# A two-layer graph-attention and expert kernel: the stretch between the two layers in another order, and the low weight parts of the first units made by VectorE instead of GpSimd

## What was changed

Units take other raw buffers (`RAW_OF`: units 3 to 8 had 0, 1, 3, 4, 2, 0 and now have 0, 2, 3, 4, 5, 1). VectorE makes all `up_lo`, and `dn_lo` from unit 5 on; `up_low(1)` and `up_low(2)` stand later than before, the latter inside `second_norm`. GpSimd makes `dn_lo` of units 0 to 4, the last ahead of the power in the second norm. ScalarE copies the last `hidT` ahead of unit 3, and casts `dn_hi` of unit 4 and `up_hi` of unit 3 ahead of the copies of `x2T`. The elu adds its part above zero first. `xn_lows` stands behind `one_hot`; `gather` runs its high parts first; fewer idle matmuls (`keep_running`) stand around `count_places`.

```diff
@@ -73,8 +73,8 @@
 HR = 3
 LAG = 2
 AHEAD = 8
-RAW_CYCLE = (3, 4, 2, 0, 1, 5)
-RAW_OF = (0, 1, 2, 0, 1) + tuple(RAW_CYCLE[u % RAW] for u in range(UN - 5))
+RAW_CYCLE = (0, 2, 3, 4, 5, 1)
+RAW_OF = (0, 1, 2) + tuple(RAW_CYCLE[u % RAW] for u in range(UN - 3))
 RAW_USE = [RAW_OF[:u + 1].count(RAW_OF[u]) for u in range(UN)]
 RAW_BEFORE = [max((v for v in range(u) if RAW_OF[v] == RAW_OF[u]), default=None) for u in range(UN)]
 
@@ -83,7 +83,9 @@
 PAIRS = UN // UPP
 PPE = UPE // UPP
 SPLIT_AT = {q - (3 if q < PAIRS // 3 else 2): (UPP * q, UPP * q + 1) for q in range(AHEAD // UPP, PAIRS)}
-ON_POOL = (6, 7)
+LOWS_AT = {q - 2: (UPP * q, UPP * q + 1) for q in range(AHEAD // UPP, PAIRS)}
+DN_ON_POOL = 5
+UP_FIRST = 4
 UPR1, DNR1 = 4, 6
 OHT_RING = 3
 EPG = 2
...
@@ -428,18 +430,14 @@
 
         def up_there(eng, u):
 
-            by_pool = sum(v in ON_POOL for v in range(u + 1))
-            if u in ON_POOL:
-                eng.wait_ge(up_lo_pool, by_pool)
-            else:
-                eng.wait_ge(up_lo_ok, u + 1 - by_pool)
+            eng.wait_ge(up_lo_ok, u + 1)
 
         def down_there(eng, u):
 
-            if u < AHEAD:
+            if u < DN_ON_POOL:
                 eng.wait_ge(dn_lo_ok, u + 1)
             else:
-                eng.wait_ge(dn_lo_dve, u + 1 - AHEAD)
+                eng.wait_ge(dn_lo_dve, u + 1 - DN_ON_POOL)
 
         def rows_bank(n):
 
@@ -673,27 +671,35 @@
                 dve.wait_ge(comb, n + 6)
                 divide(g, a, hs)
 
-            def split_lo(u):
+            def up_low(u):
 
                 dve.wait_ge(up_hi_ok, u + 1)
                 uh, ul, dh, dl = places(u)
                 nc.vector.tensor_tensor(ul, raw_at(u)[:, 0:WUP], uh.bitcast(F32), ALU.subtract).then_inc(up_lo_ok, 1)
-                if u >= AHEAD:
-                    dve.wait_ge(dn_hi_ok, u + 1)
-                    nc.vector.tensor_tensor(dl, raw_at(u)[:, WUP:], dh.bitcast(F32), ALU.subtract).then_inc(dn_lo_dve, 1)
-
-            def x2(k):
+
+            def down_low(u):
+
+                dve.wait_ge(dn_hi_ok, u + 1)
+                uh, ul, dh, dl = places(u)
+                nc.vector.tensor_tensor(dl, raw_at(u)[:, WUP:], dh.bitcast(F32), ALU.subtract).then_inc(dn_lo_dve, 1)
+
+            def x2():
 
                 dve.wait_ge(less_one, 1)
-                dve.wait_ge(ez_ok, k + 1)
-                nc.vector.scalar_tensor_tensor(ez[:, k, :], ez[:, k, :], 1.0, acc[:, k, :], ALU.min, ALU.add).then_inc(x2_ok, 1)
-                dve.wait_ge(x2_ok, 2 * k + 1)
-                nc.vector.scalar_tensor_tensor(acc[:, k, :], bank[2 + k][:], 0.0, ez[:, k, :], ALU.max, ALU.add).then_inc(x2_ok, 1)
+                for k in range(RT):
+                    dve.wait_ge(proj_ready, k + 1)
+                    nc.vector.scalar_tensor_tensor(acc[:, k, :], bank[2 + k][:], 0.0, acc[:, k, :],
+                                                   ALU.max, ALU.add).then_inc(above_ok, 1)
+                for k in range(RT):
+                    dve.wait_ge(ez_ok, k + 1)
+                    dve.wait_ge(above_ok, k + 1)
+                    nc.vector.scalar_tensor_tensor(acc[:, k, :], ez[:, k, :], 1.0, acc[:, k, :],
+                                                   ALU.min, ALU.add).then_inc(x2_ok, 1)
 
             def second_norm():
 
-                dve.wait_ge(x2_ok, 2 * RT)
                 for k in range(RT):
+                    dve.wait_ge(x2_ok, k + 1)
                     nc.vector.bn_stats(bst[:, k, :], acc[:, k, :]).then_inc(xn_ok, 1)
                 for k in range(RT):
                     dve.wait_ge(xn_ok, k + 1)
@@ -702,6 +708,7 @@
                 v, y, t_, r, b = (rs[:, i, :] for i in range(5))
                 dve.wait_ge(xn_ok, n)
                 nc.vector.tensor_scalar(v, mv[:, :, 1], EPS, None, ALU.add).then_inc(var_ok, 1)
+                up_low(2)
                 dve.wait_ge(rs_ok, 1)
                 nc.vector.tensor_tensor(t_, y, y, ALU.mult).then_inc(xn_ok, 1)
                 dve.wait_ge(xn_ok, n + 1)
@@ -841,10 +848,15 @@
             def all_rows():
 
                 X_lows()
+                for u in range(UP_FIRST, AHEAD):
+                    up_low(u)
+                for u in range(DN_ON_POOL, AHEAD):
+                    down_low(u)
                 for u in range(UN):
                     hidden(u)
                     if u + AHEAD < UN:
-                        split_lo(u + AHEAD)
+                        up_low(u + AHEAD)
+                        down_low(u + AHEAD)
                     if u >= UPE and (u - LAG) % UPE == UPE - 1:
                         take_y((u - LAG) // UPE)
                 take_y(E - 1)
@@ -858,14 +870,26 @@
                     if p < PAIRS:
                         if i == PPE - 1 and e + 2 < HALVES:
                             Xe_low(e + 2)
+                        if p == 0:
+                            up_low(4)
                         product(p)
                         if p >= 1:
                             hidden_low(p - 1)
-                        if i == 0 and e % EPG == 0 and e + EPG < E:
+                        if p == 0:
+                            up_low(5)
+                        if p == 1:
+                            up_low(6)
+                            up_low(7)
+                        if i == 1 and e % EPG == 0 and e + EPG < E:
                             one_hot(e + EPG)
                             one_hot(e + EPG + 1)
-                        for u in SPLIT_AT.get(p, ()):
-                            split_lo(u)
+                        for u in LOWS_AT.get(p, ()):
+                            up_low(u)
+                        if p in (1, 2):
+                            for u in ((5,), (6, 7))[p - 1]:
+                                down_low(u)
+                        for u in LOWS_AT.get(p, ()):
+                            down_low(u)
                     elif p == PAIRS:
                         hidden_low(p - 1)
                 for t in range(RT):
@@ -928,8 +952,7 @@
                     uv_low(REST[n])
                 if n in MAKE:
                     uv_make(MAKE[n])
-            split_lo(0)
-            split_lo(1)
+            up_low(0)
             for at in range(SLOTS, SLOTS + 8):
                 if at in TAKE_AV:
                     take_av(TAKE_AV[at])
@@ -938,22 +961,19 @@
                         combine(NG - 1, slice(0, HG - 1))
                     take_sums(TAKE[at])
             combine(NG - 1, slice(HG - 1, HG))
-            split_lo(2)
-            split_lo(3)
-            for k in range(RT):
-                x2(k)
+            up_low(1)
+            x2()
             second_norm()
             select()
-            xn_lows()
             take_places()
             one_hot(0)
             one_hot(1)
+            xn_lows()
             make_gates()
             look_for_crowd()
-            split_lo(4)
             Xe_low(0)
-            split_lo(5)
             Xe_low(1)
+            up_low(3)
             is_crowded = dve.value_load(crowded[0:1, 0:1])
             with dve.If(is_crowded == 0):
                 own_rows()
@@ -1076,30 +1096,25 @@
             for n in range(UPH - POOL_LEAD, SLOTS):
                 own_block(n)
 
-            def split_lo(u):
+            def down_low(u):
 
                 uh, ul, dh, dl = places(u)
-                if u in ON_POOL:
-                    pool.wait_ge(up_hi_ok, u + 1)
-                    nc.gpsimd.tensor_tensor(ul, raw_at(u)[:, 0:WUP], uh.bitcast(F32), ALU.subtract).then_inc(up_lo_pool, 1)
                 pool.wait_ge(dn_hi_ok, u + 1)
                 nc.gpsimd.tensor_tensor(dl, raw_at(u)[:, WUP:], dh.bitcast(F32), ALU.subtract).then_inc(dn_lo_ok, 1)
 
             for u in range(3):
-                split_lo(u)
+                down_low(u)
 
             pool.wait_ge(hidT_raw, NG)
             nc.gpsimd.iota(place_no[:], pattern=[[1, PLACES]], base=0, channel_multiplier=0,
                            allow_small_or_imprecise_dtypes=True).then_inc(place_fill, 1)
             nc.gpsimd.affine_select(out=before[:], in_=ones_bf[:], compare_op=ALU.is_ge, fill=0.0, base=-1,
                                     pattern=[[1, P]], channel_multiplier=-1).then_inc(place_fill, 1)
-            pool.wait_ge(x2_ok, 2 * RT - 1)
-            split_lo(3)
+            down_low(3)
+            pool.wait_ge(x2_ok, RT)
+            down_low(4)
             pool.wait_ge(var_ok, 1)
             nc.gpsimd.tensor_tensor(rs[:, 1, :], rs[:, 0, :], minus_half[:, 0:RT], ALU.pow).then_inc(rs_ok, 1)
-            pool.wait_ge(gate_dve, PLACED)
-            for u in range(4, AHEAD):
-                split_lo(u)
 
         @block.scalar
         def _(act):
@@ -1133,16 +1148,24 @@
                 act.wait_ge(hidT_raw, g + 1)
                 nc.scalar.copy(hidT[:, g, :], bank[6 + g % 2][:, 0:R]).then_inc(hidT_ok, 1)
 
-            def split_hi(u, units=1):
+            def up_high(u, units=1):
 
                 act.wait_ge(raw_in[RAW_OF[u]], 16 * RAW_USE[u])
                 if u >= UPR:
```

(55 more changed lines are left out.)

## The computation

```python
def _L0_gnn_ref(x, adj, W_seq, a1, a2, W_out, b_out):
    seq = (x @ W_seq).reshape(N, H, DH)                  # N 2048, H 16, DH 32
    score1 = jnp.einsum('nhd,d->hn', seq, a1)
    score2 = jnp.einsum('nhd,d->hn', seq, a2)
    scores = jax.nn.leaky_relu(score1[:, :, None] + score2[:, None, :], negative_slope=ALPHA)
    scores = scores + (1.0 - adj)[None, :, :] * MASK_VAL
    attn = jax.nn.softmax(scores, axis=-1)
    hidden = jnp.einsum('hij,jhd->ihd', attn, seq).reshape(N, D_IN)
    return jax.nn.elu(hidden @ W_out + b_out)
...
    scores = jnp.einsum('bsd,ed->bse', x, Wg)            # E 8 experts, K 2 of them for a row
    topk_scores, topk_idx = jax.lax.top_k(scores, K)
    topk_probs = jax.nn.softmax(topk_scores, axis=-1)
    gating = jnp.sum(jax.nn.one_hot(topk_idx, E, dtype=x.dtype) * topk_probs[..., None], axis=-2)
    h1 = jnp.einsum('bsd,ehd->bseh', x, W1)              # hidden 1024, D 512
    h2 = jnp.einsum('bsd,ehd->bseh', x, W2)
    expert_out = jnp.einsum('bseh,edh->bsed', jax.nn.silu(h1) * h2, W3)
    y = jnp.einsum('bse,bsed->bsd', gating, expert_out)
...
    x = x + _L0_gnn_ref(_layernorm(x, axis=-1), adj, ...)
    x = x + _L0_ffn_ref(_layernorm(x, axis=-1)[None], ...)[0]
```

## Where the time went without the edit

| | |
|---|---|
| time, median of 3 runs (lowest, highest) | 372.46 us (372.03, 372.52) |
| time of the profiled execution, its span on the slowest core | 372.4 us, 370.7 us |
| spans of the 8 cores | 364.6 to 370.7 us |
| busy: PE, DVE, ACT, POOL | 348.9, 312.8, 260.3, 134.9 us |
| up_lo by DVE (L680), one | 1243 ns, x62 |
| dn_lo by DVE (L683), one | 683 ns, x56 |
| dn_hi by ACT (L1145), one | 627 ns, x64 |
| load of a unit, issue to landing, median | 6.8 us, 768 KB |
| PE busy and granted clock, 185 to 190 us | 4.04 us, 0.50 |
| the same, 190 to 195 and 195 to 200 us | 4.95 us, 0.84 and 5.00 us, 0.66 |
| the same, 205 to 210 and 210 to 215 us | 4.51 us, 1.00 and 4.62 us, 1.00 |
| moved by DMA, 175 to 185 and 210 to 215 us | 134 and 353 GB/s |
| the same, 225 to 265 us | 40.00 us, 1.00 (DVE 35.80 us) |

### One profiled run, no edit

How to read it: one execution, slowest core, us unless ns; L and a number is a source line. 1 busy time by engine, 2 the same in 40 slices (tenths; PEclk the granted TensorE clock), 3 DMA queues, 4 the chain that set the end, 5 groups by cost and what they waited for, 6 DMA issues and landing times.

```text
span 370.7 us, 6222 instructions; the slowest of 8 cores (364.6 to 370.7 us)
## 1 busy us (share of the span) xinstructions
PE 348.9 (94%) x2190; PEld 287.6 (78%) x2190; DVE 312.8 (84%) x543; ACT 260.3 (70%) x487; POOL 134.9 (36%) x115
## 2 busy tenths in 40 slices
PE   7999999959999799999799899999999999999993
PEld 7996789948989678885554778888888888888882
DVE  3887289998999998898868799969899998989852
ACT  1734277977889899997168378948786868778730
POOL 1441122799997899999121910000000000000000
PEclk9988999998999989998968999999999999999999
DMA  7975200000001007730581779968999999999201
GB/s 190 294 114 31 44 3 0 2 0 16 20 15 27 14 18 200 203 110 0 155 297 60 269 267 318 342 256 285 306 314 318 310 327 320 309 317 312 116 2 64
DMA packets 18135, 60.80 MB, mean 164 GB/s; under 512 B 4257, under 2 KB 6321, under 8 KB 18098
## 3 DMA queue, kind: packets, MB, share of 16 engines
q1 hardware_dynamic: 15986, 59.81, 50.7%
q0 software_dynamic: 2112, 0.52, 2.5%
HBM read 61.36 MB, written 0.54 MB: 167 GB/s over the span
## 4 chain that ended last, share of the span: by engine, by line
PE 62%; DVE 16%; POOL 12%; issue 5%; DMA 2%; ACT 1%; DVEq 0%; POOLq 0%
PE bank L1322 12%; PE bank L1324 11%; PE bank L1323 11%; POOL mask L1065 10%; PE bank L1632 4%; PE bank L1382 3%; PE bank L1600 2%; DVE mask L627 2%; POOL uv L1072 2%; DVE uvf L579 2%; PE bank L1491 2%; DVE uvr L602 2%; DVE oh L788 2%; DMA w_raw<-ffn_w 2%; PE bank L1356 2%
## 5 line engine op out<-in xcount | busy, mean ns | idle before, releaser
L1065 POOL TENSOR_SCALAR mask<-s_bc,s_neg 128x256 uint8<-128x256 f32 x64 | 89.1, 1411 | 5.0 <-PE bank L1382 4.9
L680 DVE TENSOR_TENSOR up_lo<-w_raw,up_hi 128x1024 fp32r<-128x1024 f32 x62 | 77.0, 1243 | 6.4 <-ACT up_hi L1144 6.2
L1128 ACT ACTIVATE mask<-s_bc,s_big 128x256 fp8e5<-128x256 f32 x170 | 71.3, 498 | 5.3 <-PE bank L1382 5.3
L1144 ACT CAST up_hi<-w_raw 128x1024 fp32r<-128x1024 f32 x64 | 67.7, 1058 | 7.9 <-PE bank L1324 4.2
L1382 PE MATMUL bank<-uv,mask 128*128 128x198 bf16 x512 | 56.2, 256 | 7.2 <-DVE mask L627 4.7
L1382 PEld LDWEIGHTS bank<-uv,mask 128*128 128x128 fp8e5 x512 | 46.6, 100 | 19.4 <-issue 7.3
L1322 PE MATMUL bank<-up_hi,Xe_hi 128*128 128x512 f32 x128 | 51.2, 400 | 1.8 <-DVE Xe_lo L795 1.8
L1324 PE MATMUL bank<-up_hi,Xe_lo 128*128 128x512 f32 x128 | 50.3, 393 | 0.0
L1323 PE MATMUL bank<-up_lo,Xe_hi 128*128 128x512 f32 x128 | 50.3, 393 | 0.0
L1145 ACT CAST dn_hi<-w_raw 128x512 fp32r<-128x512 f32 x64 | 40.1, 627 | 0.0
L683 DVE TENSOR_TENSOR dn_lo<-w_raw,dn_hi 128x512 fp32r<-128x512 f32 x56 | 38.2, 683 | 0.0
(11 more groups left out here) (203 smaller groups left out, 696.1 us busy)
## 6 DMA issues: line engine op xcount, KB each, us to landing
w_raw<-ffn_w SPq DMA_DIRECT2D x64, 768.0 KB, 6.8
xall<-x SPq DMA_DIRECT2D x4, 512.0 KB, 7.0
xall<-x SPq DMA_DIRECT2D x2, 1024.0 KB, 15.4
s_bc<-s_rows SPq DMA_DIRECT2D x16, 128.0 KB, 3.3
w_seqT<-W_seqT SPq DMA_DIRECT2D x1, 1024.0 KB, 10.4
w_out<-W_out SPq DMA_DIRECT2D x1, 1024.0 KB
adj<-adjT POOLq DMA_DIRECT2D x4, 128.0 KB, 6.9
acc<-x SPq DMA_DIRECT2D x1, 512.0 KB
```

What stands on the lines that cost most here:

```text
L680: nc.vector.tensor_tensor(ul, raw_at(u)[:, 0:WUP], uh.bitcast(F32), ALU.subtract).then_inc(up_lo_ok, 1)
L1065: nc.gpsimd.tensor_scalar(mask[:, n % RING, k, :].bitcast(U8), s1_bc[:, h % S1_RING, :], s2_neg[:, BJ * b + k, h:h + 1], float(ONE8), ALU. ...
L1128: last = nc.scalar.activation(mask[:, n % RING, k, :], s1_bc[:, h % S1_RING, :], ACT.Relu, scale=BIG, bias=s2_big[:, BJ * b + k, h:h + 1], ...
L1144: nc.scalar.copy(uh, raw_at(u)[:, 0:WUP]).then_inc(up_hi_ok, 1)
```

## Measured

Change in run time: +2.3%.

The changed kernel takes 381.8 us (381.23 to 382.43), against 372.4 us (372.03 to 372.52) measured beside it: ratio 1.0233, 95% interval 1.0191 to 1.0275, so 9.4 us slower. The spans of the cores are 372.4 to 379.5 us where they were 364.6 to 370.7 us, and all eight are longer. The traces compared are those of the slowest core of each kernel.

A forecast was written before the change was run, and what follows sets the result against it. Between attention and experts the wait that ends last bounds the kernel; from 215 us TensorE is always busy with the same work. Loss up to the gather 5.6 + clock 1.5 - one-hots 1 = 6.1 us slower: 378.5 us, range 375 to 382.

The forecast's parts named there:

- the load of unit 4 in the chain of norm and gate: Between attention and experts: norm and gate both wait for unit 4's load, behind up_low(2); 4.6 to 6.6 us lost.
- The earlier projection: Last projection, hidT copy first: starts about 2.6 us earlier, may take 1.9 instead of 3.8 us; variance at 189 to 191 us.
- The chain behind the variance: Variance to power: up_low(2) 1.2, load 6.2, cast 0.6, dn_lo 1.3, power 0.7, about 10.0 us where it had 1.0.
- The lower clock: Gather and first pair: TensorE, idle some 9 us during the load, starts them at a lower granted clock, 1 to 2 us.
- The step that failed: Experts: TensorE always busy from 215 us; VectorE's five up_lo and three dn_lo in the first pairs stall up to 1 us.
- The one-hots: Ahead of the experts: one-hots that took 5.34 us beside GpSimd cost TensorE about 1 us, which comes back.
- The way to the other side: Unit 4's load lands in about 2.2 us, its chain hides behind the earlier projection: 371.5 us; chance of faster 0.10.

## Review

### Why the prediction was right, and where it was too small

The forecast was 378.5 us, 375 to 382 us, slower. The kernel takes 381.8 us: the direction and the main mechanism were right, the size was 3.3 us short, nearly the edge of the range.

In the two profiled executions the slowest cores differ by 8.8 us (379.5 and 370.7 us). Of that 5.6 us are lost up to the first pair of units, 4.4 us between the third and the eighth pair, and 1.2 us are won between the first and the third. The forecast had 5.6 us up to the gather, 1.5 us for a lower clock on top, 1 us back, and in its sum nothing for a stall in the experts. The 1.5 us did not come; without them it would have said 377.0 us, so that it came as near as it did is in part luck.

**The main cause: the load of unit 4 in the chain of norm and gate, forecast rightly.** The changed assignment of raw buffers put unit 4 into buffer 2. Its load then had to wait for `up_low(2)`, which VectorE does only behind the variance, and both ScalarE (dn_hi of unit 4 ahead of the copies of x2T) and GpSimd (dn_lo of unit 4 ahead of the power) waited for that load. With the two buffers exchanged alone the kernel took 374.8 us instead of 381.8 us: 7.0 of the 9.4 us. With the load left late, and the work on unit 4 and the casts of unit 5 moved behind the norm, it took 373.2 us. So it is the place of the wait that costs, the late load hardly.

**The earlier projection: right.** The forecast had ScalarE's copy of the last hidT, moved ahead of unit 3, bring about 2.6 us to the last projection, and 1.9 us more at full clock. The projection started 2.7 us earlier and took 2.0 instead of 3.8 us; the variance came at 188.8 us (forecast 189 to 191 us).

**The chain behind the variance: right on the slowest core.** It runs over `up_low(2)`, unit 4's load, ScalarE's cast and GpSimd's low part to the power of the norm. Forecast were 10.0 us, measured 9.9 us (188.81 to 198.73 us), of which the load is 5.89 us; forecast for the gather was 205.6 to 207.6 us, measured 206.6 us. The other cores show that the load is not always so long: it took 5.87 to 6.03 us on cores 0, 3, 4 and 6, and 3.94 to 4.31 us on cores 1, 2, 5 and 7. The first four have spans of 378.0 to 379.5 us, the others of 372.4 to 375.0 us. The forecast had its 6.2 us from the slowest core of the old kernel, and the slowest core is what the time goes by. The Trainium skill, page "DMA: Bandwidth & Descriptors", section "Anatomy of one DMA — SWDGE (gpsimd) path", fits a DMA issued from GpSimd as about 2.0 us and its bytes at 436 GB/s, by which 768 KB are an estimated 3.8 us. These loads are issued by SyncE; on four cores they come near that estimate, on the other four they take some 2 us more.

**The lower clock: the mechanism right, the place wrong.** The forecast had 1 to 2 us for the gather and the first pair, run at a lower granted clock after TensorE's idle time, on top of the chain. TensorE did idle for 10.0 us, and its granted clock was 0.62 from 190 to 195 us, 0.50 and 0.51 from 195 to 205 us, that is 1.2 GHz; but it was the 16 matmuls of the gate scores that paid, 3.6 us where the forecast had 1.5 us in its chain and the old kernel took 1.95 us. By 205 us the clock was back at 1.00, 2.4 GHz, and gather and first pair ran at it: from gather to first pair it took 3.35 us, as before. So this term did not come on top; its cost lay inside the chain to the gather, where the last copy of x2T ended at 198.6 us, about as much ahead of the forecast 199.4 to 201.3 us. The Trainium skill, page "TensorE: Matmul & The Clock Gate", section "What's actually happening", has 1.2 GHz for an idle array; the rows agree in that the clock fell while TensorE did nothing.

**The step that failed: that TensorE stays busy from 215 us on, with up to 1 us of stall for VectorE's new work, which the sum left out.** In the changed kernel it idled for 3.3 us between 234 and 249 us, and from the third to the eighth pair it took 28.9 instead of 24.5 us. The forecast counted how long VectorE's added work takes, five up_lo and three dn_lo, and found it nearly to fit between the first pairs. It did: TensorE waited for nothing from the first pair up to 234.7 us. What the forecast left out is that a raw buffer is free only when its dn_lo is made. VectorE made unit 5's at 221.6 us, where GpSimd had made it by 207.0 us, so unit 11 was loaded that late, and units 12 and 13 behind it. ScalarE stood waiting for units 12 and 13 with its `act_s` behind them, VectorE for `act_s`, and 13 us after the late dn_lo TensorE for VectorE. With the dn_lo of units 5 to 7 back on GpSimd alone, TensorE had no idle time from 225 to 250 us and took 24.5 us from the third to the eighth pair; the kernel took 377.7 us, a time too scattered (376.1 to 381.8 us) to size the gain by. With the buffers exchanged too it took 370.9 against 374.8 us. The stall was sized at up to 1 us and is worth 3.8 us of the kernel's time.

**The one-hots: the size right, only in part for the reason given.** About 1 us was to come back where four one-hots had taken 5.34 us beside GpSimd. They take 1.12 us now, and 1.2 us are won up to the third pair. But TensorE's wait behind the one-hots was 0.48 us in the old kernel; another of 0.49 us, for Xe_lo behind an up_lo of VectorE, is gone as well. And the same companionship does no harm in the kernel with both the buffers exchanged and the dn_lo of units 5 to 7 on GpSimd, where two up_lo take 4.45 us beside three dn_lo and TensorE stays busy. The Trainium skill, page "SBUF — State Buffer", section "SBUF: two separate sides", says that a VectorE operation with two inputs in SBUF and a GpSimd operation that reads SBUF take turns on a shared port; the up_lo, 1.21 us alone and 2.2 us there, agrees.

**The way to the other side** that the forecast named, a load landing in 2.2 us, did not come about: it took 5.9 us on the slowest core, at a mean of 134 GB/s, and 3.9 us at the least on any. A better one existed and the runs show it: with the two buffers exchanged and the three dn_lo back on GpSimd, the rest of the change is worth 0.4% (370.9 against 372.6 us).

### What to carry to other kernels

A rotation of buffers decides which instruction a load waits for: before renumbering it, look for each load at where the last reader of its old contents stands in that engine's program, and at who waits for the load ahead of work that needs nothing of it. When work moves from an idle engine to a busier one, count not only whether it fits there but when it frees the buffer that it reads; the price shows up a ring of buffers later, on another engine, and the engine that the profile names is not the one that was late. An engine that feeds the critical one may be slowed by a neighbour at no cost, as here, as long as the buffers come free early. And look at more than the slowest core before taking a duration from it.

### What was not expected of the hardware

The same load takes 4 or 6 us, by the core. Unit 4's load, 768 KB into empty queues, took 5.89 us on the slowest core of the changed kernel, 5.88 us on that of the kernel with the buffers exchanged, where it was issued 6.4 us earlier, 5.46 us with only the dn_lo of units 5 to 7 put back on GpSimd, and 5.94 us with both of these changes. But in the changed kernel four of the eight cores had it in 3.94 to 4.31 us. In each pair of neighbours (cores 0 and 1, 2 and 3, 4 and 5, 6 and 7) the core that issued it later, counted from its own first instruction, waited longer: in the changed kernel 5.87 to 6.03 against 3.94 to 4.31 us, and the same order holds in all four pairs of each of those other three kernels. It fits that the two share something that the earlier one already uses; from 190 to 195 us core 1 moved 422 GB/s and core 0 152 GB/s. That is not shown, as no run held one of the two back, and each core's times count from its own start. Even the short ones are well above the 2.2 us that a unit takes at the 354 GB/s of 200 to 205 us on the slowest core. So a load that a chain waits for has to be counted at its time from an empty queue, on the core where it is longest, and not at the rate of the stream.
